# Neighbour tables in units of four slots, one buffer of weighted rows in the last attention, and the gathers of places moved to the first dense attention

**Profile.** One profiled execution on the slowest core, in us unless ns is written; L12 is line 12 of the kernel. 1 busy time (PEld: TensorE's weight loads), 2 busy tenths in 40 slices (PEclk: granted clock), 3 DMA queues, 4 the chain that ended last, 5 costly groups with the idle time before them and its releaser, 6 DMA issues. The chain is left out here.

```text
span 5132.0 us, 67166 instructions
## 1 busy us (share of the span) xinstructions
PE 2850.4 (56%) x15435; PEld 2103.3 (41%) x15474; DVE 3184.9 (62%) x7737; ACT 1636.9 (32%) x2992; POOL 2068.7 (40%) x1967
## 2 busy tenths in 40 slices
PE   0540065798798695376844499869301133443447
PEld 0430055687687585255632144357200111222224
DVE  8886687676677656234437644442467677777774
ACT  0233043575575121143421444322101222222222
POOL 1136411100100251677742000026377777777771
PEclk9999999899898797688976699979655566766669
DMA  0412344542542323011115544522333333333220
GB/s 32 76 20 45 16 184 181 179 138 69 182 138 72 113 66 98 11 35 35 39 48 199 201 159 156 172 92 67 129 83 94 92 84 79 97 88 80 72 60 18
DMA packets 341256, 487.23 MB, mean 95 GB/s; under 512 B 171623, under 2 KB 259055, under 8 KB 339058
## 3 DMA queue, kind: packets, MB, share of 16 engines
q1 hardware_dynamic: 207778, 269.98, 16.9%
q0 software_dynamic: 86064, 176.05, 13.0%
q10 hardware_dynamic: 47264, 39.68, 2.4%
HBM read 369.96 MB, written 137.24 MB: 99 GB/s over the span
## 5 line engine op out<-in xcount | busy, mean ns | idle before, releaser
L2332 POOL DMA_INDIRECT l3a_got<-rows,l3a_idx x896 | 984.1, 1098 | 312.9 <-issue 273.6
L2427 PE MATMUL ps<-l3a_xt,l3a_w 128*128 128x512 f32 (+1 forms) x448 | 267.2, 760 | 664.2 <-ACT l3a_h L2371 664.2
L1662 PE MATMUL ps<-l0a_all_rows,l0a_w 128*128 128x257 f32 x2500 | 556.9, 382 | 28.3 <-DVE l0a_w L1782 28.3
L1662 PEld LDWEIGHTS ps<-l0a_all_rows,l0a_w 128*128 128x128 f32 x2500 | 476.1, 191 | 101.9 <-issue 32.0
L2054 PE MATMUL ps<-l2a_table,l2a_count 128*128 128x512 bf16 x1837 | 413.7, 386 | 70.9 <-ACT l2a_count L1999 64.3
L2427 PEld LDWEIGHTS ps<-l3a_xt,l3a_w 128*128 128x128 f32 x448 | 112.7, 277 | 798.1 <-issue 797.8
L2735 POOL DMA_INDIRECT l1a_got<-rows,l1a_idx x384 | 382.8, 997 | 131.8 <-issue 125.3
L2356 ACT ACT_TABLE_LOAD x99 | 127.0, 1283 | 793.3 <-DVEq L2497 793.3
L2054 PEld LDWEIGHTS ps<-l2a_table,l2a_count 128*128 128x128 bf16 x1875 | 185.7, 99 | 299.2 <-issue 85.2
L2758 PE MATMUL ps<-xt,l1w_w 128*128 x640 | 207.9, 484 | 149.2 <-ACT l1a_h L2812 104.2
L1587 ACT ACTIVATE l0a_low<-ps,l0a_factors x650 | 254.7, 510 | 85.8 <-PE ps L1652 78.3
(11 more groups left out here) (995 smaller groups left out, 6641.8 us busy)
## 6 DMA issues: line engine op xcount, KB each, us to landing
l0a_held<-counts SPq DMA_DIRECT2D x130, 640.0 KB, 3.9
counts<-count_held SPq DMA_DIRECT2D x13, 3200.0 KB, 9.9
l2a_held<-counts SPq DMA_DIRECT2D x65, 640.0 KB, 3.9
l3a_got<-rows,l3a_idx POOLq DMA_INDIRECT x896
l_y<-l1a_y_sb ACTq DMA_DIRECT2D x20, 640.0 KB, 3.4
l2a_table<-rows SPq DMA_DIRECT2D x16, 640.0 KB, 5.7
l2a_state<-l2a_seen SPq DMA_DIRECT2D x1, 9984.0 KB
l2a_seen<-l2a_state POOLq DMA_DIRECT2D x12, 768.0 KB, 5.9
```

The costliest lines, as they stand in the source:

```text
L1662: ins = pe.matmul(sums_of(n, k, D + 1), w[:, at, k * P:(k + 1) * P], all_rows[:, at, 1:RW], start=(at == 0), stop=False)
L2332: pool.indirect_dma_start(out=got[:, at:at + RW], out_offset=None, in_=rows[:, :], in_offset=bass.IndirectOffsetOnAxis(ap=idx[:, a, k:k + ...
L2427: ins = pe.matmul(ps[:, m, 0:size * P], w1[:, x, k, m * P:(m + 1) * P], xt[:, 0:size, k, :], start=(k == 0), stop=(k == KT - 1))
```

**Old kernel.**

| what | value |
|---|---|
| time, median of 3 runs | 5134.56 us (5133.2 to 5135.75) |
| profiled execution, its own time | 5133.6 us |
| its span in the trace | 5132.0 us |
| VectorE (DVE) busy | 3184.9 us, 62% |
| TensorE (PE) busy | 2850.4 us, 56% |
| GpSimd (POOL) busy | 2068.7 us, 40% |
| ScalarE (ACT) busy | 1636.9 us, 32% |
| mean granted TensorE clock | 0.823 |

**Computes.**

```python
h = (x @ W)                                    # 3125 x 8 x 32
e = leaky_relu(a_src[src] + a_dst[dst], 0.2)   # per edge and head
ee = exp(e - segment_max(e, dst)[dst])
alpha = ee / (segment_sum(ee, dst)[dst] + 1e-16)
x = x + relu(segment_sum(h[src] * alpha, dst) + bias)
...
out = x_norm + sum over the two best of 8 experts of gate * (gelu(x_norm @ w1 + b1) @ w2 + b2)
```

**Patch.** The main table now has blocks (units) of 4 slots, with at least 5 of them in a tile, as the gate table had with 3. In the graph stage a unit is one DMA, as before. `steps_of`, until now used for the gate graph alone, also plans the steps of the main graph: a tile with an odd number of units has one step of a single unit and one with an even number has two, at its end; all others are steps of two units (8 slots). The last attention takes its steps from that plan. Its gathers are still issued 8 slots at a time, over the total number of units rounded up to 8 units. It has one buffer of weighted rows where it had two: the first of the sums (8 rows to 4) comes right behind the products, and only the others are left for the time of the next exponentials. ScalarE writes the exponentials once, and VectorE copies them into the rows' 33rd column. `count_neighbours` and `attend_features` read the table in the new units. The 25 indirect DMAs that gather the nodes' places in the router's order leave the graph stage and stand at the start of `attend_dense` of the first layer.

```diff
@@ build_graphs
                 sizes_of(g, 0)
+                steps_of(m, False)
                 steps_of(g, True)
...
                 features(20, NT)
-                pool.wait_ge(ranks_in, 16)
-                for t in range(NT):
-                    pool.indirect_dma_start(
-                        out=c.place[:, t:t + 1], out_offset=None, in_=ranks[:, :],
-                        in_offset=bass.IndirectOffsetOnAxis(ap=c.node[:, t:t + 1].bitcast(U32), axis=0),
-                        bounds_check=last_node, oob_is_err=False).then_inc(placed, 16)
                 pool.wait_ge(loaded_x, 16 * NT)
-                pool.wait_ge(placed, 16 * NT)
@@ count_neighbours
-    UNITS = WIDE // SLOTS
-    blocks = table.shape[0] // (P * SLOTS)
+    UNITS = WIDE // UNIT
+    blocks = table.shape[0] // (P * UNIT)
...
-                eng.dma_start(tile[:, par, :].rearrange("p (u s) -> p u s", s=SLOTS),
-                              table[bass.ds(at * (P * SLOTS), P * WIDE), 0].rearrange("(u p s) -> p u s", p=P, s=SLOTS)).then_inc(landed, 16)
+                eng.dma_start(tile[:, par, :].rearrange("p (u s) -> p u s", s=UNIT),
+                              table[bass.ds(at * (P * UNIT), P * WIDE), 0].rearrange("(u p s) -> p u s", p=P, s=UNIT)).then_inc(landed, 16)
@@ attend_dense
             def _(pool):
-                if clear:
+                if ranks is not None:
                     pool.memset(out[:, :], 0.0).then_inc(emptied, 1)
+                    last_rank = pool.to_reg(P * c.NT - 1)
+                    for t in range(c.NT):
+                        pool.indirect_dma_start(
+                            out=c.place[:, t:t + 1], out_offset=None, in_=ranks[:, :],
+                            in_offset=bass.IndirectOffsetOnAxis(ap=c.node[:, t:t + 1].bitcast(U32), axis=0),
+                            bounds_check=last_rank, oob_is_err=False).then_inc(placed, 16)
+                    pool.wait_ge(placed, 16 * c.NT)
@@ attend_heads_beside_experts
-        v = sb("v", [P, 2 * SLOTS * VW])
+        rows_v = sb("v", [P, SLOTS, H, DH + 1])
...
-                with sp.Fori(0, (total + (RING - 1)) // RING) as q:
+                with sp.Fori(0, (total + (2 * RING - 1)) // (2 * RING)) as q:
                     for a in range(RING):
 
                         when(sp, c, gathered[a], (q + 1) * (16 * SLOTS))
-                        sp.sem_inc(arrived, 1)
+                        sp.sem_inc(arrived, 2)
                         load(q * RING + (RING + a), a)
...
-                def weights(b):
+                def weights(lo):
 
                     act.wait_ge(shifted, 1)
                     act.sem_clear(shifted)
-                    act.activation(valued_of(b)[:, :, :, DH], d[:, 0:SLOTS, :], ACT.Exp)
-                    act.activation(p, d[:, :, :], ACT.Exp).then_inc(exped, 1)
...
+                    act.activation(p[:, lo:SLOTS + 1, :], d[:, lo:SLOTS + 1, :], ACT.Exp).then_inc(exped, 1)
+
+                def tile(t, at):
+                    b0, pairs, alone = bounds_of(act, t)
+                    weights(0)
                     at(0)
...
+                    with act.Fori(1, pairs) as i:
+                        weights(0)
+                    with act.Fori(0, alone) as i:
+                        weights(UNIT)
                     at(1)
...
-                def edges(t, b, opening):
+                def edges(t, b, unit, lo, opening):
                     ch.restart()
-
-                    when(dve, c, arrived, b + 1)
-                    scores = buffer(b)[:, :, D:RW]
-                    er = c.er[:, bass.ds(t * 8, H)].unsqueeze(1).broadcast_to([P, SLOTS, H])
-                    ch(dve.tensor_tensor(e[:, 0:SLOTS, :], scores, er, ALU.add))
-                    ch.add(dve.tensor_scalar(scores, e[:, 0:SLOTS, :], 0.0, FLOOR, ALU.mult, ALU.add))
...
+                    parts = [(unit + h, lo + h * UNIT) for h in range((SLOTS - lo) // UNIT)]
+                    here, through, last = slice(lo, SLOTS), slice(lo, SLOTS + 1), len(parts)
+
+                    when(dve, c, arrived, unit + last)
+                    er = c.er[:, bass.ds(t * 8, H)].unsqueeze(1).broadcast_to([P, UNIT, H])
+                    for u, at in parts:
+                        ch.add(dve.tensor_tensor(e[:, at:at + UNIT, :], unit_of(u)[:, :, D:RW], er, ALU.add))
+                    ch.join()
+                    for u, at in parts:
+                        ch.add(dve.tensor_scalar(unit_of(u)[:, :, D:RW], er, 0.0, FLOOR, ALU.mult, ALU.add))
...
                     ch.add(dve.tensor_tensor(acc[:, :, :], acc[:, :, :], spread(p[:, SLOTS, :], DH + 1), ALU.mult))
-                    for y in range(2):
-                        lo, hi = y * HALF, (y + 1) * HALF
-                        ch.add(dve.tensor_tensor(valued_of(b)[:, lo:hi, :, 0:DH], buffer(b)[:, lo:hi, 0:D].rearrange("p s (h d) -> p s h d", h=H),
-                                                 p[:, lo:hi, :].unsqueeze(3).broadcast_to([P, HALF, H, DH]), ALU.mult))
-                    ch.join()
-                    dve.sem_inc(valued, 2)
...
+                    rows = rows_v
+                    ch.add(dve.tensor_copy(rows[:, 0:SLOTS - lo, :, DH], p[:, here, :]))
+                    for u, at in parts:
+                        ch.add(dve.tensor_tensor(rows[:, at - lo:at - lo + UNIT, :, 0:DH], unit_of(u)[:, :, 0:D].rearrange("p s (h d) -> p s h d", h=H),
+                                                 p[:, at:at + UNIT, :].unsqueeze(3).broadcast_to([P, UNIT, H, DH]), ALU.mult))
+                    ch.join()
+                    dve.sem_inc(valued, last)
+                    if last == 2:
+                        ch.add(dve.tensor_tensor(rows[:, 0:UNIT, :, :], rows[:, 0:UNIT, :, :], rows[:, UNIT:SLOTS, :, :], ALU.add))
+                    ch.join()
...
-                def tile(t, b0, b1, at):
+                def tile(t, at):
                     ch.restart()
+                    b0, pairs, alone = bounds_of(dve, t)
+                    u0 = dve.value_load(base_row[0:1, bass.ds(t, 1)], min_val=0, max_val=blocks)
+                    u1 = dve.value_load(step_rows[0:1, 3, bass.ds(t, 1)], min_val=4, max_val=blocks)
...
-                    edges(t, b0, True)
+                    edges(t, b0, u0, 0, True)
                     at(0)
-                    with dve.Fori(b0 + 1, b1) as b:
-                        edges(t, b, False)
+                    with dve.Fori(1, pairs) as i:
+                        edges(t, b0 + i, u0 + i * 2, 0, False)
+                    with dve.Fori(0, alone) as i:
+                        edges(t, b0 + pairs + i, u1 + i, UNIT, False)
                     ch.restart()
                     at(1)
-                    add_sums(b1)
+                    add_sums()
@@ gnn_transformer_kernel
-    in_main, in_gate = (SLOTS, 2), (UNIT, 3)
+    in_main, in_gate = (UNIT, 5), (UNIT, 3)
```

More of the change, by code:

```diff
@@ L173, in allot, with build_graphs @@
         self.stored, self.stored_too, self.sized, self.padded = (sem(n) for n in ("stored", "stored_too", "sized", "padded"))
-def build_graphs(nc, c, m, g, weight, weights_main, wide_row, setting, x):
+def build_graphs(nc, c, m, g, weight, weights_main, wide_row, setting, x, ranks):
     NT = c.NT
@@ L184, in build_graphs @@
     first, second = (nc.dram_tensor(f"main_{n}", (P * F + HALO, 2), I32, kind="Internal").ap() for n in ("first", "second"))
-    ranks = nc.dram_tensor("gate_ranks", (P * NT, 1), I32, kind="Internal").ap()
     with stage(nc, "graphs") as st:
@@ L229, in build_graphs @@
         staged, sent, free = ([[sem(f"{n}_{s}{a}") for a in "ab"] for s in range(2)] for n in ("staged", "sent", "free"))
-        ranks_in, placed = sem("ranks_in"), sem("placed")
+        ranks_in = sem("ranks_in")
         cleared_x, loaded_x = sem("cleared_x"), sem("loaded_x")
@@ L1373, in _ @@
                 ch(dve.tensor_tensor(size[:, 0:c.NT], base_f[:, 1:c.NT + 1], base_f[:, 0:c.NT], ALU.subtract))
-                ch(dve.tensor_scalar(size[:, :], size[:, :], float(SLOTS), None, ALU.mult))
+                ch(dve.tensor_scalar(size[:, :], size[:, :], float(UNIT), None, ALU.mult))
                 two = size[:, :].rearrange("o (i t) -> o i t", t=2)
@@ L1473, in _, with attend_dense @@
                     dve.sem_inc(told, 1)
-def attend_dense(nc, c, name, counts, rows, own_rows, out, clear):
+def attend_dense(nc, c, name, counts, rows, own_rows, out, ranks):
     RW = D + 2
@@ L1502, in attend_dense @@
         warmed, warm = sb("warmed", [P, 1]), sem("warm")
+        placed = sem("placed")
         chain_sem, cleared, loaded, known = (sem(n) for n in ("chain", "cleared", "loaded", "known"))
@@ L2078, in _ @@
                 ch(dve.tensor_copy(wide_i[:, 0:1], deepest[:, 0:1]))
-                ch(dve.tensor_scalar(wide_i[:, 0:1], wide_i[:, 0:1], EXACT // SLOTS - 1, None, ALU.add))
-                ch(dve.tensor_scalar(wide_i[:, 0:1], wide_i[:, 0:1], (EXACT // SLOTS).bit_length() - 1, None, ALU.logical_shift_right))
```

(99 more changed lines are left out.)

**Outcome.** The edit cost 1.4% of the run time.

The changed kernel takes 5205.51 us (median of 6, 5198.2 to 5211.65) against 5133.88 us before (median of 6): slower, 1.0139 times, with a 95% interval of 1.0126 to 1.0152. The profiled execution spans 5201.5 us (before 5132.0 us).

The account below looks back on a forecast made before the run. It took the sync queue's table writes to bound the graph stage and VectorE the last attention: 5134.6 + 60 + 25 = 5220 us, less 5 for TensorE waits, gives 5215 us, range 5160 to 5255.

Parts of the forecast that it names:

- Both places that it named: Graph stage, with more sync-queue table writes, about 60 us longer; last attention, with more VectorE work, 25 us longer.
- 60 in the graph stage: Graph stage: 52 more main-table writes on the sync queue, 68 us, less its 7 to 8 us lead over VectorE.
- 25 in the last attention: Last attention: VectorE gains 95 us of work, uses up its 70 us of waits, and the stage gets 25 us longer.
- VectorE's extra work: Last attention: 78 us for steps of eight, 8 us for steps of four, plus register loads, 95 us in all.
- the waiting that was to absorb it: Last attention: VectorE's 70 us of waits for arrivals, all to be used up by its added work.
- The price of one write: Graph stage: each of 52 more sync-queue writes costs the queue's pace, about 1.37 us, 68 us together.
- Moving the 25 gathers of places: Graph stage: these gathers end before VectorE does, so moving them out gives nothing.
- The attention's sign: Last attention: longer, though fewer gathers would save GpSimd 45 to 67 us if it stayed the limit.
- the other side: GpSimd stays the attention's limit, 64 gathers go, waits shrink (90 us), half the graph-stage writes hide: 5075 us; faster, chance 0.06.
- The 5 us taken off for waits on TensorE: Whole sum: 5 us subtracted because VectorE's longer steps absorb waits on TensorE.

**Why the prediction was right, and which of its terms were not.**

The forecast was slower, 5215 us with 5160 to 5255; the time is 5205.51 us. Both places that it named carry the cost, and both with about the size given: 44 us of 60 in the graph stage, 19 us of 25 in the last attention. The terms inside the two sums were less good, and in the attention the size was luck: VectorE's extra work and the waiting that was to absorb it were both put about 35 us too high.

**The main cause: in the graph stage the main table is written by twice as many DMAs, in runs half as long.** The sync queue writes the even tiles' blocks of the main table and then those of the gate table. Units of four slots made 111 writes out of 59, in runs of 16 bytes instead of 32, and the gate table, unchanged, ended 52.9 us later; counting began at 682.8 us instead of 638.4 us. With the main table written two units to a DMA in runs of 32 bytes (65 writes; the tables' contents are mixed up, sizes kept) the kernel took 5166.9 us against 5208.7 us for the changed kernel beside it, and counting began at 646.4 us instead of 685.4 us: 39 of the 42 us. The 8 us that remain to the 638.4 us of before are the queue's too: VectorE still waited 11.8 us at the barrier, against 1.8 us before. The same 65 writes in runs of 16 bytes gave back 26 us, on a chip where counting had begun at 699.1 us: the queue's last write came 35.8 us sooner, but VectorE's own work, late on that chip, then set the end.

**The price of one write was too high.** The prediction took the queue's mean pace over 59 writes, 1.37 us, for each of 52 more and wrote 68 us (the product is 71 us). But that average holds what comes once per tile, two register loads and the start of a loop, which does not double. The two traces give the price itself: first to last issue went from 79.6 to 131.3 us for 52 more writes, 0.99 us each. At that price 22 of the first 79.6 us are left for 12 changes of tile, 1.8 us each. From the 52.9 us by which the queue ended later goes the time by which it had been earlier than VectorE. Counting began 14.6 us behind the queue's last gate write before the change and 6.1 us behind it after, so that is 8.5 us, and 44.4 us are left, where the prediction had 68 less 8.

**The size of the runs was not in the prediction.** It priced writes by number. What the size is worth alone is not shown, as the 65 writes ran with 32-byte runs on one chip and with 16-byte runs on another. Counting began at 646.4 us in the one and at 673.2 us in the other, but with all 111 writes the two chips had differed by 14 us already (685.4 and 699.1 us); about 13 us are left for the size, an estimate. VectorE's wait for the gate graph's order, which goes over DRAM at the same time, was 27.3 us with the 65 writes in 32-byte runs and 34.7 us with the 111 in 16-byte runs on the same chip. The Trainium skill, on its page "DMA: Bandwidth & Descriptors", section "Specifications", puts the smallest transfer at line rate at 512 bytes. The runs here are far below that in both kernels. The traces agree as far as they go: 65 writes of the same bytes took 92.3 us in 32-byte runs and 107.6 us in 16-byte runs, on the two chips.

**Moving the 25 gathers of places gave nothing**, as predicted. With them back in the graph stage counting began at 699.6 us, and at 699.1 us without them on the same chip, and all stages ahead of the last attention took 3770.9 and 3770.4 us: the queue's writes end the stage, not GpSimd.

**The attention's sign was right: taking work from GpSimd gave little, because VectorE had only 70 us of waiting for it to give.** GpSimd lost 32 gathers and 76 us of its own work, and none of it showed, since it then waited 151 us for VectorE instead of 31 us. This is where the expected gain of the finer table went. (For the other side the prediction let 64 gathers go, where its own count was 32 to 48.)

**The size, 19 us for 25, came of two errors that offset each other.** The prediction gave VectorE 95 us more and let it use up all 70 us of its waits for arrivals. In fact those waits fell by 33 us, from 70.3 to 37.3 us, and VectorE gained 61 us: 51 at the tiles' starts and 10 of busy time (979.4 to 989.7 us). Its other waits shrank by about 9 us, and 61 - 33 - 9 is the 19 us.

**The 95 us of VectorE's new work were also put in the wrong place.** Predicted were 0.9 us for each of 87 steps of eight (78 us), 8 us for the steps of four, and 9 us for the register loads. Measured: in the timelines a step of eight takes 8.64 us instead of 8.55 us, so 87 of them would be 8 us more; 38 steps of four at 5.61 us replace 25 steps of eight, 213 against 214 us; and the wait at the tile's start grew from 50.9 to 101.7 us, 51 us. The first sum was only moved from one side of the exponentials to the other, and the copy and the extra short operations lengthen the step by only 0.09 us there. So the register loads are what made the attention slower. They follow one another every 0.63 to 0.70 us in front of the tile's first instruction. The prediction counted five more per tile at 9 us in all. They were three more, five in place of two, and cost 51 us, 0.68 us each. With two of the five dropped on VectorE, and one on ScalarE, the attention took 1423.0 us instead of 1450.3 us with all five on the same chip, which is also 8 us less than before the change. So with three loads the finer table is worth something in the attention; with five it costs. The Trainium skill's "DMA: Bandwidth & Descriptors", section "Latency and other measured facts", has about 600 ns as the least time of such a register load. The trace agrees if a load is counted from its start to the next one's, 0.63 us; the load's own record is 0.30 us.

**The 5 us taken off for waits on TensorE did not come.** VectorE's waits for the experts' products were 52.8 us before and 53.5 us after.

**Left out altogether: counting, 5 us.** Reading the table in twice as many runs, of 16 bytes, takes GpSimd 1147 ns per issue instead of 880 ns, and the first block lands later (VectorE waited 4.1 us for it instead of 2.8 us). Not all of the 5 us were traced.

Open: why one chip's graph stage was 14 to 16 us longer with 16-byte runs. It was seen in two kernels (699.1 and 699.6 us) against 682.8 and 685.4 us elsewhere; the changed kernel itself was not run there. The kernel before took only 4 us longer on that chip (5138.66 and 5134.45 us).

**What to carry to other kernels.**

When a table's block is halved, count the DMAs that write it and the bytes of one run, and price a further write by the difference of two counts or with the cost per tile taken off, not by the queue's mean pace. When two engines are nearly balanced, sum the waits of both first: work taken from one is worth at most the other's waiting. The scalars loaded into registers at the head of a tile stood in the open here (51 us for three more of them in 25 tiles), so load few and work out the rest from them.

**What the runs showed of the hardware that was not expected.**

- A register load from SBUF on VectorE's sequencer comes every 0.63 to 0.70 us. Over 25 tiles the waiting before the tile's first instruction was 50.9 us with two loads, 66.8 us with three and 101.7 us with five.
- A write of 256 runs of 16 bytes took (574.7 - 467.1) / 64 = 1.68 us, one of 128 runs of 32 bytes with the same bytes (558.2 - 465.9) / 64 = 1.44 us, tile overhead included. The two ran on different chips, and with 111 writes of 128 runs of 16 bytes these chips had 1.25 and 1.20 us, so a part of the difference may be the chip's.
- The same writes may differ by 14 to 16 us of a stage between chips, while the last attention with five loads agreed within 4.1 us in four runs on these two chips (1448.6 to 1452.7 us, besides 1450.2 us in the trace after).
